# A new order of loads in the opening of a transformer kernel, and two of its norms applied by ACT

### Which function is being tuned?

```
x = x + L0_xattn(layernorm(x), ctx, mask)   # cross attention, self attention (16 heads of 8), a feed-forward of 512;
                                            # after each: h @ w + b, + residual, layernorm * g + be
x = x + L0_ffn(layernorm(x))                # router over 8 experts, top 2, capacity 640, and a shared expert of 1024
x = x + L1_xattn(layernorm(x), ctx)         # two-way attention with a gate
x = x + L1_ffn(layernorm(x))                # 8 experts, each choosing 33 rows of a batch
```

### Which lines change?

- **Opening.** The preparation of units 0 and 1 is taken out of the beats and written out ahead of them on every engine, in an order of need, and the beats start at -11, with the first scores. Keys are multiplied before the rows are transposed. SP loads pa in two parts (the cross attention's 516 columns first), the context in four (groups 0, 1, 2 and 3, the rest at beat 7) and the rows in two (4 rows, the other 9 at beat 5). The constant rows of set 2 go in beat 0. ACT issues the mask's load, the spreading of the key parts 2 and 3 that it can release itself, and the mask rows. The keys' slots of unit 0 have a semaphore of their own (d_k0), and only they hold back the staging of unit 1's queries. The bias products go to beats -4 to 1.
- **Norms.** LN0 and the second LNF norm are applied by ACT: out = scale * x + bias, four activations of 128x128. POOL makes the bias: ln_scale_shift has eight instructions instead of six, and gives 1/deviation and -mean/deviation. In ACT's beat both stand near the end, behind the exponential. LN0 of unit 2 is at ACT's first beat. The first LNF norm, LNA and the norms of L1 stay as they were.
- **Waits.** DVE's statistics wait for the scale of two norms before, POOL's new scale for the application of two before, the first scores for d_k0, POOL's gain step for the rows' second part.

Cut to what is spoken of:

```diff
-BEAT0, BEAT1 = -24, NCH + 32
+BEAT0, BEAT1 = -11, NCH + 32
...
-def prep(i):
-    return 8 * i - (5 if i == 1 else 0)
 def first(i):
 
-    return {1: -21, 2: -13}.get(i, 8 * i - 22)
+    return 8 * i - 22 if i > 2 else BEAT0
+def rests(i, x):
+    return 4 * i + ((1, 3, 2, 4) if i < 2 else (1, 2, 3, 4))[x]
...
+        def d_k(i):
+            return d_qk[i % 3] if i else d_k0
         def qk_full(i):
 
-            return d_qk[i % 3], 32 + 224 * (i // 3 + 1)
+            return d_qk[i % 3], 32 + 224 * (i // 3 + 1) - (0 if i % 3 else 96)
...
-            load_x(0)
-            e.dma_start(mk_[:, 0, 0:C], A["mask"]).then_inc(d_mask, 16)
-            e.dma_start(CST[:, :], cst).then_inc(d_cst, 16)
-            load_x(1)
-            e.dma_start(pa, A["pa"]).then_inc(d_wa, 16)
-            e.dma_start(CT[:, 0:2 * GB * C], A["ctxT"][:, 0:2 * GB * C]).then_inc(d_ct, 16)
-            L.wait_ge(v_cst, 2)
-            ones_rows(0)
-            load_x(2)
-            ones_rows(1)
-            ones_rows(2)
-            e.dma_start(rows[:, :], A["rows"].to_broadcast([128, NR * 128])).then_inc(d_rows, 16)
...
+            load_x(0)
+            e.dma_start(CST[:, :], cst).then_inc(d_cst, 16)
+            e.dma_start(pa[:, 0:516], A["pa"][:, 0:516]).then_inc(d_wa, 16)
+            e.dma_start(ctg(0), A["ctxT"][:, 0:GB * C]).then_inc(d_ct[0], 16)
+            load_x(1)
+            L.wait_ge(v_cst, 2)
+            ones_rows(0)
+            spread_open(0)
+            e.dma_start(ctg(1), A["ctxT"][:, GB * C:2 * GB * C]).then_inc(d_ct[1], 16)
+            ones_rows(1)
+            spread_open(1)
+            L.wait_ge(a_f, 2)
+            spread_k(0, 1, (0, 3, 5))
+            load_x(2)
+            L.wait_ge(a_f, 4)
+            spread_q(0, 1, (0, 1, 2))
+            L.wait_ge(g_rest, rests(0, 2))
+            spread_k(0, 3, (2,))
+            L.wait_ge(a_mid, 2)
+            spread_q(0, 2, (3, 4))
+            L.wait_ge(g_rest, rests(0, 3))
+            spread_q(0, 3, (5,))
+            L.wait_ge(a_f, 6)
+            spread_k(1, 1, (0, 3, 5))
+            e.dma_start(rows[:, 0:512], A["rows"][:, 0:512].to_broadcast([128, 512])).then_inc(d_rows, 16)
+            L.wait_ge(a_f, 8)
+            spread_q(1, 1, (0, 1, 2))
+            L.wait_ge(a_mid, 4)
+            spread_q(1, 2, (3, 4))
+            L.wait_ge(g_rest, rests(1, 3))
+            spread_q(1, 3, (5,))
+            e.dma_start(CT[:, 2 * GB * C:4 * GB * C], A["ctxT"][:, 2 * GB * C:4 * GB * C]).then_inc(d_ct[0], 16)
+            load_x(3)
+            e.dma_start(pa[:, 516:], A["pa"][:, 516:]).then_inc(d_wa, 16)
...
+                if n == 5:
+                    L.wait_ge(d_rows, 16)
+                    e.dma_start(rows[:, 512:], A["rows"][:, 512:].to_broadcast([128, NR * 128 - 512])) \
+                        .then_inc(d_rows, 16)
+                if n == 7:
+                    L.wait_ge(d_ct[0], 32)
+                    e.dma_start(CT[:, 4 * GB * C:], A["ctxT"][:, 4 * GB * C:]).then_inc(d_ct[0], 16)
...
+                    L.wait_ge(d_k0, 96)
...
+            keys(0)
+            ta(0)
+            queries(0)
+            values(0)
+            keys(1)
+            ta(1)
+            queries(1)
...
-                for j in range(2):
-                    if n == 2 * j:
-                        bias_turn(j)
-                    if n == 2 * j + 1:
-                        bias_out(j)
+                if n == -4:
+                    bias_turn(0)
+                    bias_turn(1)
+                if n == -3:
+                    bias_out(0)
+                if n == 0:
+                    bias_out(1)
...
+                if n == -4:
+                    values(1)
...
+            L.wait_ge(d_x[0], 16)
+            ln_stats(LN0, 0, grp(XO, 0))
...
+            L.wait_ge(d_x[1], 16)
+            ln_stats(LN0, 1, grp(XO, 1))
...
-                        if d == 27:
-                            ln_apply(LNF, 2 * g + 1, grp(XB, g), grp(XO, g))
...
-                    if kind == "c" and n == {0: -20, 1: -17, 2: -11}.get(i, 8 * i - 21):
-                        ln_apply(LN0, g, grp(XB, g), grp(XO, g))
...
+            def ln_apply(kind, x, dst, src):
+                s = lns[kind][x % 2]
+                L.wait_ge(g_y[kind], x + 1)
+                for b in range(GB):
+                    ins = e.activation(dst[:, b, :], src[:, b, :], ACT.Identity, bias=s[:, 44 + b:45 + b],
+                                       scale=s[:, 36 + b:37 + b])
+                ins.then_inc(v_ap[kind], 1)
...
+            def spread_part(i, part, slots):
+                for s in slots:
+                    e.dma_start(SETS[i][1][s:128:8, :, 0:GB * C], SF[2 * i][part][:, 0:GB * C]).then_inc(d_k(i), 16)
+            def spread_mask(i):
+                src = msk[:, i * GB * C:(i + 1) * GB * C].unsqueeze(1).to_broadcast([16, 8, GB * C])
+                L.wait_ge(d_msk, 64)
+                e.dma_start(SETS[i][1][6:128:8, :, 0:GB * C], src).then_inc(d_qk[i], 16)
+            ln_apply(LN0, 0, grp(XB, 0), grp(XO, 0))
+            open_keys(0)
+            turned(5, 0, (p_ta, 1), a_xt)
             L.wait_ge(v_m, 1)
             for h2 in range(2):
                 e.dma_start(by_part[:, 8 * h2:8 * h2 + 3, :], parts).then_inc(d_msk, 16)
+            middle(0, (g_rest, rests(0, 0)), GB * C)
+            open_queries(0)
+            ln_apply(LN0, 1, grp(XB, 1), grp(XO, 1))
+            middle(1, (g_rest, rests(0, 1)), 512)
+            L.wait_ge(a_mid, 1)
+            spread_part(0, 2, (1, 4))
+            spread_mask(0)
+            turned(5, 1, (p_ta, 2), a_xt)
+            open_keys(1)
+            va(0)
+            L.wait_ge(d_k0, 96)
+            open_queries(1)
+            middle(2, (g_rest, rests(1, 0)), GB * C)
+            L.wait_ge(a_mid, 3)
+            spread_part(1, 2, (1, 4))
+            middle(3, (g_rest, rests(1, 1)), 512)
+            L.wait_ge(g_rest, rests(1, 2))
+            spread_part(1, 3, (2,))
+            spread_mask(1)
...
+                for i in range(NU):
+                    d, (kind, g) = n - 8 * i, UNITS[i]
+                    if kind == "s" and d == 27:
+                        ln_apply(LNF, 2 * g + 1, grp(XB, g), grp(XO, g))
+                    if kind == "c" and i > 1 and n == first(i) + (i > 2):
+                        ln_apply(LN0, g, grp(XB, g), grp(XO, g))
...
+            def ln_scale_shift(kind, x):
+                s = lns[kind][x % 2]
+                m2 = s[:, 24:32].rearrange("p (b n) -> p b n", n=2)
+                y, h, t, nb = s[:, 36:40], s[:, 32:36], s[:, 40:44], s[:, 44:48]
+                L.wait_ge(v_mv[kind], x + 1)
+                if x > 1:
+                    L.wait_ge(v_ap[kind], x - 1)
+                L.tick(e.tensor_scalar(h, m2[:, :, 1], EPS, 1.0, ALU.add, ALU.mult))
+                L.own_done()
+                L.tick(e.tensor_tensor(y, h, mhalf[:, 0:GB], ALU.pow))
+                L.own_done()
+                L.tick(e.tensor_tensor(t, y, y, ALU.mult))
+                L.own_done()
+                L.tick(e.tensor_tensor(t, t, h, ALU.mult))
+                L.own_done()
+                L.tick(e.tensor_scalar(t, t, 0.5, -1.5, ALU.mult, ALU.add))
+                L.own_done()
+                L.tick(e.tensor_tensor(t, t, y, ALU.mult))
+                L.own_done()
+                L.tick(e.tensor_tensor(nb, t, m2[:, :, 0], ALU.mult))
+                e.tensor_scalar(y, t, -1.0, None, ALU.mult).then_inc(g_y[kind], 1)
...
+            ln_scale_shift(LN0, 0)
+            ln_scale_shift(LN0, 1)
+            for i in range(2):
+                rest(2 * i, (a_f, 4 * i + 2), g_rest, GB * C)
+                rest_mid(2 * i, (a_mid, 2 * i + 1), (g_rest, rests(i, 0)), g_rest, GB * C)
+                rest(2 * i + 1, (a_f, 4 * i + 4), g_rest, 512)
+                rest_mid(2 * i + 1, (a_mid, 2 * i + 2), (g_rest, rests(i, 1)), g_rest, 512)
+                if i == 0:
+                    ln_scale_shift(LN0, 2)
...
-                    if kind == "c" and n == first(i) and i != 2:
-                        ln_scale(LN0, g)
+                    if kind == "c" and i > 2 and n == first(i):
+                        ln_scale_shift(LN0, g)
...
-                            ln_scale(LNF, 2 * g + 1)
+                            ln_scale_shift(LNF, 2 * g + 1)
```

149 lines of the change are left out of this document (75 added, 74 removed).

### Where does the old version spend its time?

How to read it: one execution, slowest core, us unless ns; L and a number is a source line. 1 busy time by engine, 2 the same in 40 slices (tenths; PEclk the granted TensorE clock), 3 DMA queues, 4 the chain that set the end, 5 groups by cost and what they waited for, 6 DMA issues and landing times.

```text
span 1149.9 us, 23311 instructions
## 1 busy us (share of the span) xinstructions
PE 992.2 (86%) x8694; PEld 776.5 (68%) x8694; DVE 701.5 (61%) x2226; ACT 567.3 (49%) x1286; POOL 461.7 (40%) x720
## 2 busy tenths in 40 slices
PE   3688888788888889988989999988997898898998
PEld 2365655566566556767887888766776686687877
DVE  4557676777767777567685333365788458356241
ACT  3366767676666756633233333223342653645453
POOL 4234454656757574475452000122454434313010
PEclk8678988978887979999999999998998999998999
DMA  8533443222222212000001333300000241330421
GB/s 192 161 99 93 125 139 96 67 70 58 84 62 79 70 47 79 10 12 9 6 4 36 91 112 90 106 17 14 19 23 15 55 127 25 71 93 19 143 60 56
DMA packets 71649, 78.59 MB, mean 68 GB/s; under 512 B 8325, under 2 KB 63732, under 8 KB 71408
## 3 DMA queue, kind: packets, MB, share of 16 engines
q1 hardware_dynamic: 66576, 70.02, 21.8%
q0 software_dynamic: 4096, 6.84, 2.7%
q10 hardware_dynamic: 864, 0.24, 0.1%
HBM read 38.25 MB, written 11.68 MB: 43 GB/s over the span
## 4 chain that ended last, share of the span: by engine, by line
PE 52%; DVE 21%; ACT 9%; POOL 9%; issue 6%; DMA 2%; SPq 1%; DVEq 0%; POOLq 0%; ACTq 0%
PE pb L1012 5%; PE pb L1002 4%; PE pb L754 4%; PE pb L839 3%; PE pb L826 3%; PE pb L828 3%; DVE arena L1143 3%; DVE XB L1108 3%; PE pb L711 3%; PE pb L602 3%; POOL arena L1851 2%; PE pb L745 2%; PE pb L746 2%; PE pb L703 2%; DVE arena L1098 2%
## 5 line engine op out<-in xcount | busy, mean ns | idle before, releaser
L1603 ACT ACTIVATE arena<-pb 77x512 f32<-77x512 f32 (+1 forms) x256 | 139.1, 599 | 81.6 <-PE pb L585 81.1
L1143 DVE TENSOR_REDUCE arena<-pb 128x4 f32<-128x308 f32 (+1 forms) x256 | 136.0, 575 | 61.7 <-PE pb L569 61.5
L1975 POOL DMA_INDIRECT arena<-yd,arena x64 | 63.8, 997 | 141.8 <-issue 141.8
L1658 ACT ACTIVATE arena<-pb 128x256 f32<-128x256 f32 x128 | 49.0, 385 | 143.0 <-PE pb L746 136.8
L1849 POOL TENSOR_SCALAR arena<-arena 128x4 f32<-128x4 f32 x64 | 12.8, 201 | 258.4 <-DVE arena L1101 256.7
L602 PE MATMUL pb<-arena 77*32 77x128 f32 (+1 forms) x2048 | 94.7, 310 | 0.0
L569 PEld LDWEIGHTS pb<-arena 64*128 64x128 bf16 x1024 | 30.9, 103 | 78.9 <-DVE arena L1143 33.8
L569 PE MATMUL pb<-arena 64*128 64x77 bf16 (+1 forms) x1024 | 51.1, 227 | 35.0 <-DVE arena L1143 21.2
L745 PE MATMUL pb<-XLT,arena 128*128 128x256 f32 x256 | 78.7, 389 | 2.1 <-DVE arena L1298 2.1
L746 PE MATMUL pb<-XLT,arena 128*128 128x256 f32 x256 | 77.5, 385 | 0.0
L1905 POOL DMA_INDIRECT xd<-XB,arena x64 | 63.8, 996 | 30.0 <-issue 19.6
(11 more groups left out here) (223 smaller groups left out, 2416.9 us busy)
## 6 DMA issues: line engine op xcount, KB each, us to landing
arena<-arena SPq DMA_DIRECT2D x190, 128.0 KB, 2.4
arena<-in_pe SPq DMA_DIRECT2D x32, 514.5 KB, 3.6
arena<-in_pr SPq DMA_DIRECT2D x8, 768.0 KB, 4.9
arena<-arena SPq DMA_DIRECT2D x46, 77.0 KB, 2.2
xd<-arena SPq DMA_DIRECT2D x8, 320.0 KB, 3.1
arena<-xd SPq DMA_DIRECT2D x8, 320.0 KB, 5.5
yd<-arena SPq DMA_DIRECT2D x8, 320.0 KB, 5.2
XO<-in_x SPq DMA_DIRECT2D x8, 256.0 KB, 4.0
```

The lines of the kernel that those rows point to most:

```text
L1143: e.tensor_reduce(NM[i % 2][0][:, b, 4 * h:4 * h + 4, h2], bk[B + h2][:, 0:4 * nk].rearrange("p (t k) -> p t k", t=4), AX, ALU.max, negate ...
L1603: e.activation(PT[n % 2][0:nk, 512 * hf:512 * hf + 512], bk[2 + hf][0:nk, :], ACT.Exp, scale=SC8).then_inc(a_exp, 1)
```

### How long did it take before?

| | us |
|---|---|
| median of 3 timed runs (1150.16 to 1150.87) | 1150.47 |
| profiled execution | 1151.73 |
| its span, first to last instruction | 1149.9 |

### Faster or slower?

Faster: a run takes 1.1% less time than it did.

Median of four runs: 1139.68 us (1137.8 to 1143.1) against 1150.67 (1150.16 to 1155.57); ratio 0.9886, 95% interval 0.9861 to 0.991 (the ratio on record isn't the quotient of the two medians, which is 0.9905). By the medians that is 11.0 us of the 15.3 forecast. The profiled execution took 1140.32 us, its span is 1138.5 us at a mean granted clock of 0.928 (before: 1151.73, 1149.9, 0.918).

A forecast was written before the change was run, and what follows sets the result against it. It took the opening to be bound by latency, and the attention beats by engines waiting in turn. Terms -7.5-3-6+2-0.8 = -15.3 us, from a median of 1150.47, gave 1135.2 us; range 1127 to 1146.

The forecast's parts named there:

- Opening up to beat 0, -7.5: Opening: earlier first slots and unit 1 staging bring beat 0 to 34.5 us against 42.06, -7.5 us.
- Beats 0 to 5, -3: Beats 0 to 5: bias products moved to beats -4 to 1 shorten two waits for TensorE, -3 us, bounds 0 and -5.
- the clock with it: Rival, 20%: the opening gives more and beats 0 to 8 also gain 4 us from a higher clock; time 1128.
- Input norms at beats 19 and 35, -6: Beats 19 and 35: taking the 3.75 us input norm off DVE saves 3 us each, -6; bounds -2.5 and -5 each.
- TensorE's wait for L1603 not grown: Sign that the forecast holds: TensorE waits no longer for ACT's exponential than before.
- the gain in beats 19 and 35 is under 1 us each: Sign that the prediction is wrong: input norms moved off DVE gain less than 1 us in each of these beats.
- Beats 51 and 67, +2: Beats 51 and 67: ACT is the late engine, so four more ACT instructions lie on the path, +2 us for both.
- The price on ACT: Norm applications on ACT: 0.28 us or a little less each in the opening, 0.25 us each in the beats.
- Expert norms, -0.8: Eight expert-row norms: -0.9 for three of them, +0.5 at 284 us, +0.45 at each of the last three; together -0.8 us.
- the slower rival of 1168: Rival, 6%: ACT's in-order wait costs 20 us at eight expert norms and 8 us at five input norms; time 1168.
- Nothing from 600 us on: From about 600 us to the end: the change touches nothing.

The follow-up runs named there:

- the second record: The changed kernel, unchanged, profiled once more and timed against the kernel before: ratio 0.9902 (0.9868 to 0.9935).
- the two records at full clock: Old opening with norms on ACT (0.9957), and changed kernel with unread TensorE matmuls in 13 later beats (0.9918); beats 0 to 8 took 19.38 and 18.25 us.

### Why was the prediction right, and where its sum was not?

The time lay in the range, 4.7 us above 1135.0; the mechanism of the opening was right nearly row for row. The input norms' term behind it was too large, and clock that I hadn't priced made up part of the difference, which is luck.

**Opening up to beat 0, -7.5.** Measured -6.85; over six further records with the new opening as it is, beat 0 stands at 34.74 to 35.86. First slots were issued at 10.41 us (I had 10.5), first scores at 22.50 (22.1), beat 0 at 35.21 (34.5). Unit 1's scores came at 31.77 instead of 30.0, still ahead of need. I read the maxima rightly as the next bound. Right, with one pair of errors that cancel: POOL's first scale was ready at 7.93 us instead of 8.5, and ACT's four applications then took 1.65 us instead of 1.1, so they ended at 9.58, where I had 9.6.

**Beats 0 to 5, -3.** Measured -4.1 to beat 8, and -5.5 in the second record. But 1.1 of it is the opening's own, by the two records at full clock; the rest is TensorE at 0.80 and 0.83 instead of 0.68. The second bias addition still waits 2.40 us. Right in sum by the wrong term: this is a part of the rival "the clock with it", which I had kept out of the sum.

**Input norms at beats 19 and 35, -6.** This is the step that failed. The cause was right (DVE's group of 3.75 us is gone, and ACT took 1.65 us beside two POOL subtractions, without loss), and 3.4 us were gained within two beats. I priced what is late next among the waits, but not the clock: the half clock that had followed the gap came later and fell on beats without a wait. I also left out that ACT's exponential would be the next late thing: the wait of 1.0 us at beats 21 and 37, so my sign "TensorE's wait for L1603 not grown" failed too (10.8 us in all, 7.5 before). Kept: 0.5 and 0 us in this record, 1.3 and 1.9 on the mean of the records. By my own sign, "the gain in beats 19 and 35 is under 1 us each", this record has the term wrong.

**Beats 51 and 67, +2.** Measured 0 and 0.2: the lead is 8.84 at beats 51 and 52, and beat 67 takes 4.98 us instead of 4.80. TensorE's wait for the exponential was 1.83 us before and is 1.83 us now; ACT's 1.64 us of norm begin at 188.60, behind that exponential. I had taken ACT for full there because that wait named it. But before the change it stood idle in front of the next exponential:

```profile
198.47 1.09 ACT L1603 ACTIVATE arena<-pb 128x512 f32<-128x512 f32 x2 [0.92 <-PE pb L585]
```

Now that one starts 1.28 us behind the second scores of beat 52 instead of 0.77, and TensorE has 3.20 us of other multiplications ahead of its use.

**The price on ACT.** 0.25 us each, read from a copy out of PSUM with no operands; measured 0.48, four in 1.65 us. The page "ScalarE: Activation LUTs" of *the Trainium skill* (What ACT_TABLE_LOAD costs) has it: 186 ns plus 0.833 ns an element with constants, 93 ns more for each scale or bias read through a pointer, 93 ns of overlap between neighbours. By that, an estimate of 479 ns each and 1.64 us for four, and the trace agrees. I had read the nearest row of the same shape instead of the nearest form of operands.

**Expert norms, -0.8.** Of the last three I read one row and took the other two for like it; they aren't. The first turn now waits 5.75 us instead of 4.74, 1.0 more where I had 0.45: the mis-sized ACT again (0.5) and POOL's two steps. The turns at 550.24 and 586.45 us wait for nothing, before and after. At the four that POOL slowed I had DVE lose 1.03 us, where its own row has 1.92 us against 1.11, 0.81. Behind beat 127 the change takes 4.6 us less, which goes with this norm and with falls of the clock that aren't there. Yet with this norm back on DVE the whole is not slower (0.9879), so what all eight are worth stays open. POOL's hold on ACT (2.10 us at 217.65) did not reach TensorE: the slower rival of 1168 is out.

**Nothing from 600 us on.** Wrong by 2.8 us of the 11.4. No edit is there; the clock's fall at 625 us went away.

Put together: 6.85 us of the opening are shown to be the change's, and 1.1 in the first beats by one pair of records. Some 3 us of the input norms are likely its own, at an uncertainty as large. The rest is where the half clock falls; why it falls there, and whether the expert norm brings the 4.6 us behind beat 127, the runs don't settle.

### What carries over to other kernels?

Where TensorE keeps losing its clock, price a saved wait twice: once for the wait, and once for where the next fall of the clock will stand, in front of a wait that hides it or of dense work, and compare two records of each program stage by stage before a gain is given to an edit. In an opening that waits for latency, cut and order the transfers by first need: that gain was where it was predicted, to 0.7 us. Take an ACT instruction's price from a row with the same kinds of scale and bias.

### What did the runs show of the hardware?

The granted clock fell from 1.00 to half behind idle times of TensorE of 1.47 and 0.85 us in one record and held in another with the same two waits. Counted from beat 0, the two records of the kernel before agree within 0.1 us in every stage up to beat 59, with the falls in the same beats; the two of the changed kernel, whose beat 0 stands 0.65 us apart, differ by 1.8 us from beat 25 to 36 and by 2.3 from 36 to 41. ACT's 128x128 instruction took 0.48 us beside POOL's 128x512 subtractions and alone; DVE's took 0.28 us alone and 0.94 beside them.
